# Two attentions of one fused kernel: VectorE's normalisation moved three batches ahead, and the value matmuls moved behind the score unit

## The chip, the core and the metric

The kernel runs on one core of one Trainium2 chip. The metric is device time in microseconds (us); less is better. TensorE is called PE here (its weight loads, which run beside its matmuls, PEld), VectorE is DVE, ScalarE is ACT, GpSimd is POOL and SyncE is SP. Each engine works off its own instructions in order and waits on semaphores for the others.

## The reference

Four residual layers over `x` of 16 batches x 112 queries x 256 columns, with a context of 375 rows x 192 columns for each batch. The change touches the first and the third.

```python
x = x + _L0_xattn_ref(_layernorm(x), ctx_768, ctx_768, ...)   # 16 heads of 16
x = x + _L0_ffn_ref(_layernorm(x), ...)                       # mixture of experts
x = x + _L1_xattn_ref(_layernorm(x), ctx_768, ...)            # 16 heads of 64
x = x + _L1_ffn_ref(_layernorm(x), ...)
# layer 1
Qp = query @ Wq + bq; K = _l2norm(key @ Wk + bk); V = value @ Wv + bv; Q = _l2norm(Qp)
attn = softmax(einsum('bhqd,bhkd->bhqk', Q, K) * SCALE)
x = einsum('bhqk,bhkd->bhqd', attn, V) @ Wo + bo + Qp         # then a layernorm of it
# layer 3
q = query @ w_q; k, v = split(context @ w_kv, 2)
attn = softmax(einsum('bhqd,bhkd->bhqk', q, k) * SCALE)
return einsum('bhqk,bhkd->bhqd', attn, v) @ w_out + b_out
```

## The kernel before

The layers run one after another, and each engine's order is the order in which its part of the code is written. Products that must be exact are split in a high and a low fp16 half (`_hi` by ACT out of PSUM, `_lo` by DVE as the rest), and three products of halves take the place of one.

**First attention (`attention0_heads`).** It runs twice, for 8 batches each. For each batch DVE scales the rows of `q` and `k` by their norms (`norm`: one instruction into `qn`, three into `kn`), PE turns them (`transposes`, 8 matmuls against the identity), ACT and DVE copy the halves out, POOL spreads `q` over the heads (`spread`), and PE computes six score units (`unit`), which ACT turns into exponentials. Then PE multiplies with the values (`values`, four quads), turns the result back (`back`), and projects it (`project`); DVE adds the projection to `qp` (`residual`). A body of batch b holds the scores of b+1, the transposes of b+2 (right behind the first score unit of b+1) and the output of b-1. There is one `qn` and one `kn`, so `norm(b)` waits until the transposes of b-1 are done, and the transposes of b wait for `norm(b)`. The bodies 2 to 5 are a hardware loop of two turns, the others are written out.

**Second attention (`attention1`).** For each batch there are 16 heads. For head h PE does the following, in this order:

- `transposes` (T): three matmuls that turn the normalised probabilities of head h into one PSUM bank, `ps_pt`. They wait until DVE has normalised head h, and until ACT has copied head h-1 out of that bank (`p_out`, into `pT`).
- at an even head `scores` (S): the scores of the heads h+4 and h+5, six matmuls that each use half of PE's rows, two side by side.
- at head `Y_AT` = 4 `project`, the output product of batch b-1, 24 matmuls.
- `piece` (P): the h-th of 16 pieces of the next batch's projections. 0 and 3 are queries (24 short matmuls), 1, 2 and 4 to 9 keys (5 matmuls of 375 columns), 10 to 15 values (5 of 512).
- at an odd head `values` (V): 12 matmuls for the heads h-3 and h-2, each on half of PE's columns, out of `pT` into `ps_o`.

`ps_o` holds four pairs of heads. After pair 3 and pair 7 ACT copies its high half out (`o_hi`), DVE the low one (`o_lo`), and the next V waits for `o_lo`. At head h ACT does in order: the high half of piece h-1 (none for value pieces), `p_out(h)`, the exponentials of head h+3 (an ACTIVATE and a read of its sum), and at some heads `o_hi`. DVE does: the normalisation of head h+1, the low half of piece h-1, at even heads the maxima of h+4 and h+5, and at some heads `o_lo` and the residual.

Of the kernel before, what the change touches and what calls it, by code (L numbers as in the profile page):

```python
# [48 lines left out]
HALF = BATCH // 2  # L49
# [19 lines left out]
HPAIRS = H1 // 2  # L69
# [15 lines left out]
def wait(eng, sem, value):  # L85

    if isinstance(value, int) and value <= 0:
        return
    eng.wait_ge(sem, value)
# [10 lines left out]
def one(i):  # L100
    return bass.ds(i, 1)
# [546 lines left out]
def attention0_heads(g, a, half):  # L648
# [8 lines left out]
    s = {n: g.sem(f"{name}_{n}") for n in names}  # L657
# [4 lines left out]
    with ExitStack() as tmp:  # L662
# [21 lines left out]
        T_AT, BACK_AT, O_AT, Y_AT = 0, 1, 3, 4  # L684
        VALUES_AT = {1: 0, 2: 1, 3: 2, 5: 3}

        def past(b):
            return not isinstance(b, int) or b > 0

        def loop(eng, body, before):  # L690
            before()
            for b in range(2):
                body(b, b, True, True)
            with eng.Fori(1, HALF // 2 - 1) as turn:
                for u in range(2):
                    body(turn * 2 + u, u, True, True)
            body(HALF - 2, 0, True, False)
            body(HALF - 1, 1, False, False)

        with g.block() as block:  # L700
            @block.sync
# [8 lines left out]
            @block.vector  # L710
            def _(dve):
                v = nc.vector

                def norm(b):

                    wait(dve, s["transposed"], b)
                    v.tensor_scalar(qn[:, :], a.qp[:, b + first, :], a.rq[:, one(b + first)], None,
                                    ALU.mult).then_inc(s["normed"], 1)
                    for t in range(KT):
                        v.tensor_scalar(kn[:, t, :], a.k[:, b * KT + t, :], a.rk[:, one(b * KT + t)], None,  # L720
                                        ALU.mult).then_inc(s["normed"], 1)

                def lo_parts(b, u):
                    dve.wait_ge(s["t_hi"], b + 1)
                    wait(dve, s["masked"], 2 * b)
                    v.tensor_tensor(qT[1][:, :, :], ps_q, qT[0][:, :, :], ALU.subtract).then_inc(s["t_lo"], 1)
                    for i in range(G0):
                        v.tensor_tensor(kT[u][1][:, i, :], ps_k[i], kT[u][0][:, i, :], ALU.subtract).then_inc(s["t_lo"], 1)

                def copy_out(b):  # L730

                    dve.wait_ge(s["pv"], b + 1)
                    wait(dve, s["back"], b)
                    v.tensor_copy(wide[:, :], ps_o).then_inc(s["copied"], 1)

                def heads_out(b):

                    dve.wait_ge(s["back"], b + 1)
                    v.reciprocal(rden[:, :], ps_back[:, :, HD0]).then_inc(s["o"], 1)
                    dve.wait_ge(s["o"], 2 * b + 1)  # L740
                    v.tensor_tensor(on[:, :].rearrange("p (h d) -> p h d", d=HD0), ps_back[:, :, 0:HD0],
                                    rden[:, :].unsqueeze(2).broadcast_to([NQ, H0, HD0]), ALU.mult).then_inc(s["o"], 1)

                def o_lo(b):
                    dve.wait_ge(s["o_hi"], b + 1)
                    v.tensor_tensor(oT[1][:, :, :], ps_ot, oT[0][:, :, :], ALU.subtract).then_inc(s["o_lo"], 1)

                def measure(b):

                    v.bn_stats(g.stats[:, b + first, :], a.qp[:, b + first, :]).then_inc(s["measured"], 1)  # L750

                def residual(b):
                    if past(b):
                        dve.wait_ge(s["zb"], 2 * b)
                    dve.wait_ge(s["y"], b + 1)
                    z = a.qp[:, b + first, :]
                    v.scalar_tensor_tensor(z, ps_y, UNSCALE, z, ALU.mult, ALU.add).then_inc(s["z"], 1)
                    if past(b):
                        measure(b - 1)

                def before():
                    for b in range(2):
                        norm(b)
                        lo_parts(b, b)

                def body(b, u, ahead1, ahead2):
                    if ahead2:
                        norm(b + 2)
                    if past(b):
                        copy_out(b - 1)  # L770
                    if ahead2:
                        lo_parts(b + 2, u)
                    if past(b):
                        heads_out(b - 1)
                        o_lo(b - 1)
                        residual(b - 1)
                    if not ahead1:
                        copy_out(b)
                        heads_out(b)
                        o_lo(b)  # L780
                        residual(b)

                loop(dve, body, before)
                dve.wait_ge(s["zb"], 2 * HALF - 1)
                measure(HALF - 1)
                dve.wait_ge(s["measured"], HALF)
# [832 lines left out]
def attention1(g, ln):  # L1619
# [3 lines left out]
    with ExitStack() as here:  # L1623
# [20 lines left out]
        s = {n: g.sem("a1_" + n) for n in names}  # L1644
# [2 lines left out]
        vv = [sbuf(g, here, f"a1_v{u}", [KW, KT, INNER]) for u in range(2)]  # L1647

        qT = [pair(g, here, f"a1_qT{u}", [P, HPAIRS, NQ]) for u in range(2)]
        P_BUFS, T_BUFS = 8, 4  # L1650
        pf = [sbuf(g, here, f"a1_p{i}", [NQ, NK]) for i in range(P_BUFS)]
        pT = [sbuf(g, here, f"a1_pT{i}", [KW, KT * NQ]) for i in range(T_BUFS)]
        neg_max = [sbuf(g, here, f"a1_max{i}", [NQ, 2]) for i in range(4)]
# [17 lines left out]

            return max(pieces.index(("q", j // 4)), pieces.index(("k", j)))

        Y_AT, EXPS_AHEAD = 4, 3
        turns = [t for i in range(PIECES) for t in (["y"] if i == Y_AT else []) + [i]]

        def bank(u, what):
# [30 lines left out]
        def following(b, u, h):  # L1708

            return (b, u, h) if h < H1 else (b + 1, 1 - u, h - H1)  # L1710
# [8 lines left out]
        with g.block() as block:  # L1719
# [26 lines left out]
            def _(pe):  # L1746
# [112 lines left out]
                def body(b, u, more):  # L1859
                    for h in range(H1):  # L1860
                        transposes(b, u, h)
                        if h % 2 == 0 and (more or h + 4 < H1):
                            scores(*following(b, u, h + 4))
                        if h == Y_AT and not (isinstance(b, int) and b == 0):
                            project(b - 1, 1 - u)
                        if more:
                            piece(b + 1, 1 - u, h)

                        if h % 2 and h > 1:
                            values(b, u, (h - 3) // 2)  # L1870
                        elif h == 1 and not (isinstance(b, int) and b == 0):
                            values(b - 1, 1 - u, HPAIRS - 1)
                    if not more:
                        values(b, u, HPAIRS - 1)
                        project(b, u)

                loop(pe, before, body)
# [2 lines left out]
            def _(act):  # L1880
# [19 lines left out]
                def p_out(b, h):  # L1900
                    n = b * H1 + h
                    act.wait_ge(s["transposed"], n + 1)
                    wait(act, s["pv"], b * HPAIRS + h // 2 - 1)
                    nc.scalar.activation(pT[h % T_BUFS][:, :], ps_pt, ACT.Copy).then_inc(s["p_out"], 1)  # L1904

                def o_hi(b, half):
# [11 lines left out]
                def body(b, u, more):  # L1918
                    for h in range(H1):
                        last_piece(b, u, h, more, piece)  # L1920
                        p_out(b, h)
                        if more or h + EXPS_AHEAD < H1:
                            exps(*following(b, u, h + EXPS_AHEAD))
                        if h == 9:
                            o_hi(b, 0)
                        if h == 1 and not (isinstance(b, int) and b == 0):
                            o_hi(b - 1, 1)
                    if not more:
                        o_hi(b, 1)
# [4 lines left out]
            def _(dve):  # L1934
# [61 lines left out]
                def body(b, u, more):  # L1996
                    for h in range(H1):
                        if more or h + 1 < H1:
                            normalise(*following(b, u, h + 1))
                        last_piece(b, u, h, more, piece)  # L2000
                        if h % 2 == 0 and (more or h + 4 < H1):
                            maxima(*following(b, u, h + 4))
                        if h == 9:
                            o_lo(b, 0)
                        if not (isinstance(b, int) and b == 0):
                            if h == 1:
                                o_lo(b - 1, 1)
                            if h == Y_AT:
                                residual(b - 1, 1 - u)
                    if not more:  # L2010
                        o_lo(b, 1)
                        residual(b, u)
                    elif not (isinstance(b, int) and b == BATCH - 2):
                        context_lo(g, dve, c, b + 2, u)
# [262 lines left out]
```

## Time and profile before

| what | us |
|---|---|
| median of 3 runs (lowest, highest) | 1503.13 (1501.86, 1507.01) |
| the profiled execution's own time | 1501.63 |
| its span, first to last instruction | 1499.9 |
| first attention, heads of batches 0 to 7, and 8 to 15 | about 85 to 160, and 222 to 310 of the span |
| second attention | about 780 to 1355 of the span |

The profile shows one execution. Its span is 1.7 us shorter than its time, and its time is 1.5 us below the median. A stage's cost is read from its own stretch, since the stages share no engine time.

### The profile page before, as it was taken

What the parts mean: (1) busy time and instruction counts of PE and PEld (TensorE: products, weight loads), DVE (VectorE), ACT (ScalarE), POOL (GpSimd) and SP (SyncE); (2) the same over time, 40 slices, a digit from 0 to 9 for tenths busy, and PEclk for the clock granted to TensorE, in tenths of its full rate; (3) what the DMA queues carried; (4) which work ended last, traced back from release to release, by engine and by line L of the source; (5) the groups of instructions that cost most, each with busy time, mean ns of one, the idle gap of its engine ahead of it and who ended that gap; (6) DMA issues with size and microseconds to landing.
All of it is one profiled execution on the core that took longest, in us unless ns stands there. A gap on an engine that the chain in (4) does not pass through costs nothing. (4 is left out here: it accounts for less than half of the span.)

```text
span 1499.9 us, 35579 instructions
## 1 busy us (share of the span) xinstructions
PE 1245.6 (83%) x12272; PEld 927.9 (62%) x12273; DVE 986.1 (66%) x2202; ACT 799.1 (53%) x2034; POOL 247.8 (17%) x263
## 2 busy tenths in 40 slices
PE   3978679926696999995269999999999999986786
PEld 2645445525686888884146777777777777763465
DVE  5844373376884555554677776777777777766998
ACT  2566246624694444441146555555555555555985
POOL 1145224440530111111010000000000000000133
PEclk9989889965898999997589999999999999997887
DMA  6011201107675555664500000000000000001000
GB/s 178 1 41 43 94 24 29 42 23 211 203 236 188 208 211 213 222 222 143 142 21 12 12 12 11 10 10 10 10 10 11 10 10 0 1 1 60 1 26 25
DMA packets 52310, 110.19 MB, mean 73 GB/s; under 512 B 5786, under 2 KB 28068, under 8 KB 51732
## 3 DMA queue, kind: packets, MB, share of 16 engines
q1 hardware_dynamic: 49012, 100.84, 21.1%
q0 software_dynamic: 3216, 8.28, 1.5%
q8 instruction: 49, 0.80, 0.2%
q14 instruction: 33, 0.27, 0.1%
HBM read 50.78 MB, written 14.71 MB: 44 GB/s over the span
## 5 line engine op out<-in xcount | busy, mean ns | idle before, releaser
L1904 ACT ACTIVATE a_pT<-psum 125x336 f32<-125x336 f32 x256 | 115.2, 450 | 144.9 <-PE psum L1819 144.7
L1953 DVE TENSOR_REDUCE a_max<-psum 112x2 f32<-112x750 f32 x128 | 119.8, 936 | 65.3 <-PE psum L1808 65.3
L1896 ACT ACTIVATE a_p<-psum,a_max 112x375 f32<-112x375 f32 x256 | 146.5, 573 | 8.0 <-DVE a_max L1953 6.9
L1497 ACT ACTIVATE m_xn<-psum,m_b 128x128 f32<-128x128 f32 x280 | 80.1, 369 | 129.1 <-PE psum L1420 124.8
L1819 PE MATMUL psum<-ident,a_p 112*125 112x112 f32 x768 | 137.0, 287 | 6.1 <-DVE a_p L1963 4.6
L1819 PEld LDWEIGHTS psum<-ident,a_p 112*125 112x125 f32 x768 | 110.1, 188 | 36.1 <-DVE a_p L1963 7.6
L1963 DVE TENSOR_SCALAR a_p<-a_p,a_recips 112x375 f32<-112x375 f32 x256 | 112.2, 440 | 5.0
L1833 PE MATMUL psum<-a_pT,a_v 125*64 125x112 f32 x1536 | 101.7, 267 | 0.0
L1889 ACT ACTIVATE a_kT_hi<-psum 128x375 f16<-128x375 f32 x128 | 62.2, 486 | 73.5 <-PE psum L1791 73.5
L804 ACT ACTIVATE a0h_p<-psum 125x896 f32<-125x896 f32 x96 | 86.2, 923 | 28.4 <-PE psum L894 27.9
L1735 POOL TENSOR_TENSOR a_base<-xs,a_bo 112x256 f32<-112x256 f32 x16 | 13.6, 853 | 529.6 <-DVE xs L1980 529.6
L1833 PEld LDWEIGHTS psum<-a_pT,a_v 125*64 125x64 f32 x1536 | 74.4, 136 | 37.9 <-ACT a_pT L1904 18.3
L1589 DVE CAST m_h_hi<-m_xn 128x512 f16<-128x512 f32 x70 | 29.9, 427 | 81.2 <-ACT m_xn L1497 78.6
L1947 DVE SCALAR_TENSOR_TENSOR a_kT_lo<-psum,a_kT_hi 128x375 f16<-128x375 f32 x128 | 69.6, 544 | 12.3 <-ACT a_kT_hi L1889 12.3
L1437 PE MATMUL psum<-m_w_hi,m_h_hi 128*128 x280 | 76.6, 274 | 0.0
L1437 PE MATMUL psum<-m_w_hi,m_h_lo 128*128 x280 | 76.3, 273 | 0.0
L1437 PE MATMUL psum<-m_w_lo,m_h_hi 128*128 x280 | 76.3, 272 | 0.0
L323 PE MATMUL psum<-ident,ln_xn 112*128 112x112 f32 x96 | 22.6, 404 | 62.9 <-DVE ln_xn L300 62.9
L1357 POOL DMA_INDIRECT m_outs<-m_out,m_xn x35 | 33.6, 960 | 234.7 <-DVE m_out L1581 232.2
L1944 DVE TENSOR_SCALAR a_v<-psum 125x512 f32<-125x512 f32 x96 | 65.7, 684 | 6.2 <-PE psum L1794 6.2
L2085 PE MATMUL psum<-f_w_hi,f_h_hi 128*112 128x256 f16 x128 | 38.7, 303 | 24.4 <-DVE f_out L2212 20.1
L323 PEld LDWEIGHTS psum<-ident,ln_xn 112*128 112x128 f32 x96 | 16.4, 219 | 68.3 <-DVE ln_xn L300 68.3
(301 smaller groups left out, 3784.0 us busy)
## 6 DMA issues: line engine op xcount, KB each, us to landing
m_raw<-m_w_in SPq DMA_DIRECT2D x72, 256.0 KB, 3.5
xT_hi<-m_w_hi SPq DMA_DIRECT2D x18, 512.0 KB
xT_lo<-m_w_lo SPq DMA_DIRECT2D x18, 512.0 KB
m_raw<-m_w_hi SPq DMA_DIRECT2D x17, 512.0 KB, 2.9
m_raw<-m_w_lo SPq DMA_DIRECT2D x17, 512.0 KB, 3.8
a0h_vb<-a_v SPq DMA_DIRECT2D x16, 421.9 KB
a0kv_ctx<-ctx_in SPq DMA_DIRECT2D x16, 375.0 KB, 7.4
a_ctx<-ctx_in SPq DMA_DIRECT2D x16, 375.0 KB, 3.0
```

The source lines that it names most:

```text
L804: nc.scalar.activation(pf[u][:, t, i * HG * NQ:(i + 1) * HG * NQ].rearrange("p (j c) -> p j c", j=2), psum[0:KW, 2 * (k % 2):2 * (k % 2) + ...
L1437: last = nc.tensor.matmul(psum[:, B_DOWN + u, 0:D], hh[u][h][:, k, 0:P], w2_part(wt, e, k), start=k == 0 and i == 0, stop=k == FT - 1 and ...
L1497: last = nc.scalar.activation(br[half][:, f * P:(f + 1) * P], psum[:, 2 * u + half, f * P:(f + 1) * P], ACT.Relu, bias=m.b1[:, e, half * H ...
L1819: last = nc.tensor.transpose(ps_pt[:, t * NQ:(t + 1) * NQ], p[:, t * KW:(t + 1) * KW], g.ident[0:NQ, 0:NQ])
L1833: last = nc.tensor.matmul(ps_o[r * HD1:(r + 1) * HD1, j % HALF_P, :], vv[u][:, t, h * HD1:(h + 1) * HD1], pT[h % T_BUFS][:, t * NQ:(t + 1) ...
L1889: nc.scalar.activation(hi, ps, ACT.Copy, scale=piece_parts(i, u)[1]).then_inc(s["piece_hi"], 1)
L1896: nc.scalar.activation(pf[h % P_BUFS][:, :], psum[0:NQ, h % 4, 0:NK], ACT.Exp, bias=neg_max[h // 2 % 4][:, h % 2:h % 2 + 1], accum_out=sum ...
L1904: nc.scalar.activation(pT[h % T_BUFS][:, :], ps_pt, ACT.Copy).then_inc(s["p_out"], 1)
L1944: v.tensor_scalar(out, ps, scale, None, ALU.mult).then_inc(s["piece_lo"], 1)
L1947: v.scalar_tensor_tensor(out, ps, scale, hi, ALU.mult, ALU.subtract).then_inc(s["piece_lo"], 1)
L1953: v.tensor_reduce(neg_max[h // 2 % 4][:, :], psum[0:NQ, first:first + 2, 0:NK], AX.X, ALU.max, negate=True).then_inc(s["max"], 1)
L1963: v.tensor_scalar(p, p, recips[j % 4][:, h % 2:h % 2 + 1], None, ALU.mult).then_inc(s["normed"], 1)
```

## The change

In the first attention `norm(b + 3)` now stands in body b, behind `o_lo(b - 1)` and ahead of `residual(b - 1)`; before, `norm(b + 2)` was the first thing of body b. All bodies are written out, on every engine. In the second attention V moves from the end of odd heads to even heads, right behind S, and works on the heads h-4 and h-3. `pT` gets 8 buffers in place of 4 for that, the projection moves from head 4 to 6, and `o_hi` and `o_lo` move from the heads 1 and 9 to 3 and 11.

```diff
         def loop(eng, body, before):
             before()
-            for b in range(2):
-                body(b, b, True, True)
-            with eng.Fori(1, HALF // 2 - 1) as turn:
-                for u in range(2):
-                    body(turn * 2 + u, u, True, True)
-            body(HALF - 2, 0, True, False)
-            body(HALF - 1, 1, False, False)
+            for b in range(HALF):
+                body(b, b % 2, b + 1 < HALF, b + 2 < HALF)
...
                     for b in range(2):
                         norm(b)
                         lo_parts(b, b)
+                    norm(2)
 
                 def body(b, u, ahead1, ahead2):
-                    if ahead2:
-                        norm(b + 2)
                     if past(b):
                         copy_out(b - 1)
                     if ahead2:
...
                         heads_out(b - 1)
                         o_lo(b - 1)
+                    if b + 3 < HALF:
+                        norm(b + 3)
+                    if past(b):
                         residual(b - 1)
...
-        P_BUFS, T_BUFS = 8, 4
+        P_BUFS = T_BUFS = 8
...
-        Y_AT, EXPS_AHEAD = 4, 3
+        Y_AT, EXPS_AHEAD = 6, 3
...
                         transposes(b, u, h)
                         if h % 2 == 0 and (more or h + 4 < H1):
                             scores(*following(b, u, h + 4))
+
+                        if h % 2 == 0 and h >= 4:
+                            values(b, u, (h - 4) // 2)
+                        elif h % 2 == 0 and not (isinstance(b, int) and b == 0):
+                            values(b - 1, 1 - u, HPAIRS - 2 + h // 2)
                         if h == Y_AT and not (isinstance(b, int) and b == 0):
                             project(b - 1, 1 - u)
                         if more:
                             piece(b + 1, 1 - u, h)
 
-                        if h % 2 and h > 1:
-                            values(b, u, (h - 3) // 2)
-                        elif h == 1 and not (isinstance(b, int) and b == 0):
-                            values(b - 1, 1 - u, HPAIRS - 1)
                     if not more:
-                        values(b, u, HPAIRS - 1)
+                        for j in range(HPAIRS - 2, HPAIRS):
+                            values(b, u, j)
                         project(b, u)
...
-                    wait(act, s["pv"], b * HPAIRS + h // 2 - 1)
+                    wait(act, s["pv"], b * HPAIRS + h // 2 - 3)
...
-                        if h == 9:
+                        if h == 11:
                             o_hi(b, 0)
-                        if h == 1 and not (isinstance(b, int) and b == 0):
+                        if h == 3 and not (isinstance(b, int) and b == 0):
                             o_hi(b - 1, 1)
```

The order of `o_lo` on DVE moves with that of `o_hi`.

DVE in the first attention, from the turning of the heads of batch 0 on; before (`a0h_on` is the divided head output, `a0h_oT_lo` the `o_lo`, `a_qp<-psum` the residual, `a0h_qn` and `a0h_kn` the normalisation, `a0h_wide` the copy-out of the next batch):

```order
L741 TENSOR_TENSOR a0h_on<-psum,a0h_rden 112x256
L746 TENSOR_TENSOR a0h_oT_lo<-psum,a0h_oT_hi 128x224
L757 SCALAR_TENSOR_TENSOR a_qp<-psum,a_qp 112x256
L694 UNCONDITIONAL_BRANCH
L694 ISA
L717 ISA
L717 TENSOR_SCALAR a0h_qn<-a_qp,a_rq 112x256
```

The same place after the change:

```order
L736 TENSOR_TENSOR a0h_on<-psum,a0h_rden 112x256
L741 TENSOR_TENSOR a0h_oT_lo<-psum,a0h_oT_hi 128x224
L712 TENSOR_SCALAR a0h_qn<-a_qp,a_rq 112x256
L715 TENSOR_SCALAR a0h_kn<-a_k,a_rk 125x256 x3
L752 SCALAR_TENSOR_TENSOR a_qp<-psum,a_qp 112x256
L729 COPY a0h_wide<-psum 128x448
```

The four normalising instructions have passed the residual, and the loop's branch and register instructions are gone.

PE in the second attention, one pair of heads with key pieces, before (`ident,a_p` is T, `a_kT,a_qT` S, `a_ctx,a_wkv` P, `a_pT,a_v` V):

```order
L1819 MATMUL psum<-ident,a_p 125x112 x3
L1808 MATMUL psum<-a_kT_hi,a_qT_hi 112x375 x2
L1808 MATMUL psum<-a_kT_lo,a_qT_hi 112x375 x2
L1808 MATMUL psum<-a_kT_hi,a_qT_lo 112x375 x2
L1791 MATMUL psum<-a_ctx_hi,a_wkv_hi 128x375
...
L1791 MATMUL psum<-a_ctx_st,a_wkv_lo 128x375
L1819 MATMUL psum<-ident,a_p 125x112 x3
L1791 MATMUL psum<-a_ctx_hi,a_wkv_hi 128x375
...
L1791 MATMUL psum<-a_ctx_st,a_wkv_lo 128x375
L1833 MATMUL psum<-a_pT,a_v 64x112 x6
```

The same pair after the change:

```order
L1816 MATMUL psum<-ident,a_p 125x112 x3
L1805 MATMUL psum<-a_kT_hi,a_qT_hi 112x375 x2
L1805 MATMUL psum<-a_kT_lo,a_qT_hi 112x375 x2
L1805 MATMUL psum<-a_kT_hi,a_qT_lo 112x375 x2
L1830 MATMUL psum<-a_pT,a_v 64x112 x6
L1788 MATMUL psum<-a_ctx_hi,a_wkv_hi 128x375
...
L1788 MATMUL psum<-a_ctx_st,a_wkv_lo 128x375
L1816 MATMUL psum<-ident,a_p 125x112 x3
L1788 MATMUL psum<-a_ctx_hi,a_wkv_hi 128x375
...
L1788 MATMUL psum<-a_ctx_st,a_wkv_lo 128x375
```

V stands between S and a piece now, and between the odd head's T and the next even head's T there is one piece and nothing else.

## Rows read from the trace of the kernel before

**Rows 1.** Windows view, second attention: us, then busy us (x instructions) of each engine, clock.

```profile
780.00:1355.00 575.00, 565.28 (x5220) 401.72 (x5216) 409.88 (x851) 332.67 (x951) 24.64 (x42) 1.00 0.03 9
```

**Rows 2.** Waits of 86 to 160 us: who waited for whom, total us, times, longest.

```profile
PE psum L876 <- DVE a0h_kn L720: 5.2, 4, 1.4
```

**Rows 3.** The same view, 222 to 310 us.

```profile
PE psum L876 <- DVE a0h_kn L720: 5.3, 4, 1.4
```

**Rows 4.** Timeline of PE, first attention: start, us, engine, line, operation [idle before <-releaser].

```profile
99.43 0.35 PE L894 MATMUL psum<-a0h_qm_hi,a0h_kT_lo 64*125 64x448 f16 x2
99.72 0.32 PE L876 MATMUL psum<-ident,a0h_qn 112*128 112x112 f32 x1
...
109.11 0.35 PE L894 MATMUL psum<-a0h_qm_hi,a0h_kT_lo 64*125 64x448 f16 x2
110.75 0.31 PE L876 MATMUL psum<-ident,a0h_qn 112*128 112x112 f32 x1 [1.28 <-DVE a0h_kn L720]
```

**Rows 5.** Timeline of DVE, first attention, at the turn of two batches.

```profile
117.27 0.39 DVE L746 TENSOR_TENSOR a0h_oT_lo<-psum,a0h_oT_hi 128x224 f16<-128x224 f32 x1 [2.19 <-ACT a0h_oT_hi L810]
119.28 0.42 DVE L757 SCALAR_TENSOR_TENSOR a_qp<-psum,a_qp 112x256 f32 x1 [1.62 <-PE psum L936]
...
119.96 0.83 DVE L717 TENSOR_SCALAR a0h_qn<-a_qp,a_rq 112x256 f32 x1
120.71 0.87 DVE L720 TENSOR_SCALAR a0h_kn<-a_k,a_rk 125x256 f32 x3
```

**Rows 6.** Timeline of PE, second attention: one pair of heads with key pieces.

```profile
1012.27 0.58 PE L1819 MATMUL psum<-ident,a_p 112*125 112x112 f32 x3
1012.78 0.37 PE L1808 MATMUL psum<-a_kT_hi,a_qT_hi 64*112 64x375 f16 x2
...
1013.40 0.33 PE L1791 MATMUL psum<-a_ctx_hi,a_wkv_hi 128*128 128x375 f16 x1
...
1014.21 0.48 PE L1819 MATMUL psum<-ident,a_p 112*125 112x112 f32 x3
1014.52 0.32 PE L1791 MATMUL psum<-a_ctx_hi,a_wkv_hi 128*128 128x375 f16 x1
...
1015.41 0.80 PE L1833 MATMUL psum<-a_pT,a_v 125*64 125x112 f32 x12
```

**Rows 7.** Timeline of PE, first attention: scores, then value matmuls.

```profile
93.65 0.35 PE L894 MATMUL psum<-a0h_qm_hi,a0h_kT_lo 64*125 64x448 f16 x2
93.93 0.78 PE L907 MATMUL psum<-a0h_p,a0h_vb 125*32 125x112 f32 x24
```

**Rows 8.** Timeline of ACT, second attention, the odd head of rows 6.

```profile
1014.41 0.49 ACT L1889 ACTIVATE a_kT_hi<-psum 128x375 f16<-128x375 f32 x1 [0.51 <-PE psum L1791]
1014.79 0.44 ACT L1904 ACTIVATE a_pT<-psum 125x336 f32<-125x336 f32 x1
...
1015.67 0.49 ACT L1889 ACTIVATE a_kT_hi<-psum 128x375 f16<-128x375 f32 x1
```

**Rows 9.** Timeline of all engines, end of the last batch of the second attention.

```profile
1343.63 0.45 ACT L1904 ACTIVATE a_pT<-psum 125x336 f32<-125x336 f32 x1 [0.36 <-PE psum L1819]
...
1344.20 0.29 PEld L1819 LDWEIGHTS psum<-ident,a_p 112*125 112x125 f32 x2 [0.78 <-issue]
```

**Rows 10.** Timeline of all engines, second attention: halves of the head outputs.

```profile
1001.62 0.54 ACT L1909 ACTIVATE a_oT_hi<-psum 128x448 f16<-128x448 f32 x1 [0.47 <-PE psum L1833]
...
1002.20 0.62 DVE L1968 TENSOR_TENSOR a_oT_lo<-psum,a_oT_hi 128x448 f16<-128x448 f32 x1 [1.28 <-ACT a_oT_hi L1909]
```

**Rows 11.** Timeline of PE, second attention: a query piece up to the value matmuls.

```profile
1003.75 0.26 PE L1782 MATMUL psum<-xT_hi,a_wq_hi 128*128 x2
...
1005.03 0.80 PE L1833 MATMUL psum<-a_pT,a_v 125*64 125x112 f32 x12
```

**Rows 12.** Timeline of PE, second attention: a value piece up to the value matmuls.

```profile
1027.05 0.38 PE L1794 MATMUL psum<-a_wkv_hi,a_ctx_hi 128*125 128x512 f16 x1
...
1028.22 0.80 PE L1833 MATMUL psum<-a_pT,a_v 125*64 125x112 f32 x12
```

More of the change, by code:

```diff
@@ L2002, in body @@
                             maxima(*following(b, u, h + 4))
-                        if h == 9:
+                        if h == 11:
                             o_lo(b, 0)
                         if not (isinstance(b, int) and b == 0):
-                            if h == 1:
+                            if h == 3:
                                 o_lo(b - 1, 1)
```

## The prediction

> **What bounds the kernel now.** I read the windows view first, then the waits of each stage, then the timelines of PE, DVE and ACT. In the second attention PE is busy for 565.28 of 575.00 us at the full granted clock, 2.4 GHz (1.00), while DVE has 409.88 and ACT 332.67 [rows 1]: time comes only from what PE spends, or loses, between its matmuls. In the first attention the waits view shows PE held by the normalisation (`a0h_kn`): 5.2 us in 4 waits in the first pass, 5.3 in 4 in the second, 1.4 at most [rows 2, 3]. The timeline gives the place. Where the transposes of b+2 find `norm` done, they start 0.29 us after the last scores of the unit ahead (99.43 to 99.72); in the four bodies of the old hardware loop it is 1.64 us (109.11 to 110.75) [rows 4].
>
> **Part 1, the normalisation.** A stalled body loses 1.64 - 0.29 = 1.35 us, eight bodies 10.8 us (the waits view's direct idle time is 10.5). DVE begins `norm` only behind the residual, and the residual waits for the projection. Ahead of that residual DVE stands idle for 1.62 us [rows 5]. `norm` takes from 119.96 to 120.71 + 0.87 = 121.58, also 1.62 us [rows 5]. Put into that gap it ends when the residual could begin: hidden, with no margin. What if it ran over? The residual, with POOL's bias and the `z` count behind it, would come later by as much. PE waits for `z` at the next transposes. The residual is issued at 119.28 and is 0.42 long [rows 5], so `z` stands at 119.70; the transposes of that body would come at 110.75 + (109.11 - 99.72) + 0.29 = 120.43 [rows 4]. 0.7 us are to spare, so an overrun below that costs nothing. Without any cover at all `norm` would cost its 1.62 us in each body, which is the old stall again. The next limit is already in the trace: the body at 99.72 has a batch to turn, one to score and one to finish, and does not wait; it takes 9.39 us up to 109.11, and no engine holds PE in it. I take -10.8 us, between -10.8 and 0. Writing out the loop removes branches and register instructions on every engine; the bodies that were written out before run at the pace just named, so I price it at nothing, some tenths either way.
>
> **Part 2, the value matmuls: what is saved.** I compare starts in one pair of heads [rows 6]. T takes 0.31 us when a piece stands ahead of it (14.21 to 14.52), and 0.51 when V does (12.27 to 12.78). A piece ahead of T takes 0.81 (13.40 to 14.21), the same piece ahead of V 0.89 (14.52 to 15.41). So at each change between full-array matmuls and those on half of the rows or columns PE loses 0.08 us at the end of the old group, and the first weights of the new group are not loaded early, which costs T another 0.12. S to V is such a change too, from half rows to half columns. The first attention has that very pair: the last scores to V take 0.28 us [rows 7], scores to a full T 0.29 [rows 4]; I take it as one ordinary change. Four changes for a pair of heads (T-S, S-P, P-V, V-T) become three (T-S, S-V, V-P). The odd piece goes from 0.89 to 0.81, the even T from 0.51 to 0.39 (0.31 and the 0.08 of T-S). The gain is 0.20 us a pair, 1.6 us for the eight pairs of a batch, 24 us for 15 batches. Bounds: 0, if S-V costs as much as S-P and P-V together, and 0.20.
>
> The Trainium skill, TensorEngine Tiling (Array Packing), section Tiling Modes, says under Key Properties that a change of tiling mode, not of the tile alone, drains TensorE. TensorE: Matmul & The Clock Gate, section Single matmul latency, puts a drain at about 175 ns; by that the estimate is 120 x 0.175 = 21 us in place of 24. The trace agrees in kind: 0.20 us for a change with its weight load.
>
> **Part 2, what it costs.** V was cover. Between the odd head's T and the next even head's T there is now one piece only, and in that time ACT must copy the one PSUM bank out. `p_out` starts 0.58 us after T (14.21 to 14.79), because the high half of the piece before (14.41) is ahead of it in ACT's queue [rows 6, 8]. From its start to the weight load of the T that waits for it are 0.57 us (1343.63 to 1344.20) [rows 9]. So the even T loads at 1.15 after the odd T and, not loaded early any more, ends 0.51 later, at 1.66. Unhindered it would end at 0.31 + 0.81 + 0.39 = 1.51. The loss is 0.15 us at each odd key piece with a key or query piece ahead of it: the heads 1, 5, 7 and 9, so 0.60 a batch. The query piece at head 3 (1003.75 to 1005.03 [rows 11], less the 0.08: 1.20 us) and the value pieces (1027.05 to 1028.22 [rows 12], 1.09) are long enough to hide 1.15.
>
> The second cost is `ps_o`. V of pair 0 waits for `o_lo` of the batch before, and V of pair 4 for that of pair 3. `o_hi` still comes behind `p_out` and an exponential, and these stand a head later than V does now. From `p_out` to the instruction behind its exponential are 0.88 us (14.79 to 15.67 [rows 8]). From `o_hi` to `o_lo` 0.58, and `o_lo` takes 0.62 [rows 10]; with 0.05 to reach PE (ACT's end at 1002.16 to DVE's start at 1002.20, rounded up) that is 1.25. At head 3: 0.58 + 0.88 + 1.25 = 2.71 us after T, while V of pair 0 could start at 0.31 + 1.20 + 0.39 + 0.62 (S [rows 6]) = 2.52. Loss 0.19. At head 11 the piece ahead is a value piece, no high half of it stands in ACT's queue, and `p_out` starts somewhat sooner; V of pair 4 could start at 0.31 + 1.09 + 0.39 + 0.62 = 2.41, the wait ends at 2.71 or up to 0.1 sooner: I take 0.25. Together 0.60 + 0.19 + 0.25 = 1.04 us a batch, 15.6 us for 15. Bounds: 0, if PE takes up the slack elsewhere, and twice that, if ACT falls behind once more.
>
> The last batch has no pieces. From its odd T to its even T there would be the bare 0.58 + 0.57 = 1.15 us, of which T itself fills 0.51: at most 0.64 x 8 pairs = 5.1 more. Some of its pairs are bare already (PE's loads idle for 0.78 ahead of such a T [rows 9]), so I take 2, between 0 and 5.1.
>
> The eight buffers of `pT` remove no wait that shows, and the projection two heads later waits for an `o_lo` that is three heads old; both cost nothing. DVE has 0.71 and ACT 0.58 of this stage [rows 1], so both keep up with a batch that is 2 per cent shorter.
>
> **Sum.** -10.8 - 24 + 15.6 + 2 = -17.2 us. Against the profiled execution's 1501.63 that is 1484.4; the median lies 1.5 above that execution, so 1486 for the median. A difference of 0.3 per cent, 4.5 us, is about what a measurement of this kernel can tell from no change.
>
> **The rivals.**
> - *The waits eat the whole saving of the second attention* (0.20 a pair taken and lost, 2 us for the last batch): 1501.6 - 10.8 + 2 = 1492.8, with the median's 1.5 1494. For it: 0.15 of 0.20 is lost already in half of the pairs. Against it: value pieces are long enough. A rule of the Trainium skill points this way: TensorEngine Tiling (Array Packing), section PSUM Bottleneck, says that packing speeds up TensorE but not the copies out of PSUM, which may then be the limit. Chance 0.20.
> - *No wait of the second attention shows*, since ACT has slack: -10.8 - 24, 1467 and 1468 for the median. For it: ACT is busy for 0.58 of the stage. Against it: the 0.57 us from copy to load are a chain, not a load. Chance 0.11.
> - *The other side, slower*: S to V costs as much as the two changes that it replaces. Then nothing is saved and the waits stay: -10.8 + 15.6 + 2 = +6.8, 1508 and 1510 for the median. It decides from a saving below 0.02 us a pair on (15 x (1.04 - 8 x 0.02) + 2 - 10.8 = +4.4, that is 0.3 per cent). Against it stands the 0.28 of rows 7 [rows 7]. Chance 0.06.
> - *The stall of the first attention only changes its name*, the transposes wait for `z` or the projection in place of `norm`: 1501.6 - 6.4 = 1495, 1497 for the median. Against it: the body that does not wait [rows 4]. Chance 0.05.
>
> **How the numbers follow.** The forecast has 0.58, with a range of its own from 1478 to 1493. The range for all takes in the two nearer rivals and goes to 1498 above and halfway to the rival without waits below, 1474; outside stay the slower rival and most of the one without waits. Faster by over 0.3 per cent (below 1498.6) are the forecast (0.58), the rival without waits (0.11), 0.17 of the one whose waits eat the saving and 0.03 of the last: 0.89. What is left of those two, 0.05, is within 0.3 per cent, and the slower rival gives 0.06.
>
> **What would show it.** Right: no PE wait on `a0h_kn` in either pass, a period of about 9.7 in place of 11.0 us for those bodies, `norm` ahead of the residual on DVE; in the second attention pairs with value pieces shorter by about 0.2 us, odd pieces of 0.81 ahead of T, key pairs shorter by less than 0.1, new PE waits on ACT's `a_pT` and on `a_oT_lo`. Wrong: transposes that wait for `a_qp`; S-V gaps much above 0.28; an even T that starts far later than 1.15 after the odd one, because an exponential stands ahead of `p_out`.

## The result and the profile after

The changed kernel takes 1488.65 us (median of 6 runs, 1486.23 to 1496.17) beside 1503.59 of the kernel before: a ratio of 0.9908, interval 0.9882 to 0.9934. A second set gave 1489.12 beside 1501.91, 0.9917 (0.9900 to 0.9934). That is 13 to 15 us; 1486.0 was predicted, with 1474 to 1498 as its range. The profiled execution took 1493.83 us (span 1492.0). It is one of the longer ones, and the runs go with the granted clock: 1496.17 at a mean of 0.910, 1486.23 at 0.918. So I compare stretches inside the traces, not spans.

**First attention.** DVE where two batches meet, after (answers to [rows 5]):

```profile
106.77 0.39 DVE L741 TENSOR_TENSOR a0h_oT_lo<-psum,a0h_oT_hi 128x224 f16<-128x224 f32 x1 [2.38 <-ACT a0h_oT_hi L807]
107.07 0.34 DVE L712 TENSOR_SCALAR a0h_qn<-a_qp,a_rq 112x256 f32<-112x256 f32 x1
107.33 0.87 DVE L715 TENSOR_SCALAR a0h_kn<-a_k,a_rk 125x256 f32<-125x256 f32 x3
108.59 0.42 DVE L752 SCALAR_TENSOR_TENSOR a_qp<-psum,a_qp 112x256 f32<-112x256 f32 x1 [0.39 <-PE psum L933]
```

The normalisation stands ahead of the residual and takes 1.13 us, from 107.07 to 108.20, where [rows 5] had 1.62; the residual still waits for PE, so 0.39 of the gap is left. PE at the next transposes (answers to [rows 4]):

```profile
109.63 0.35 PE L891 MATMUL psum<-a0h_qm_hi,a0h_kT_lo 64*125 64x448 f16 x2
109.91 0.32 PE L873 MATMUL psum<-ident,a0h_qn 112*128 112x112 f32 x1
```

They start 0.28 us after the last scores. The waits of PE in 86 to 160 us are now these, none of them on `a0h_kn` (answers to [rows 2]):

```profile
PE psum L891 <- ACT a0h_p L801: 1.7, 3, 1.0
PE psum L914 <- DVE a0h_wide L729: 0.7, 1, 0.7
```

From transposes to transposes the eight bodies take 9.68 us each; before they took 11.02 to 11.11.

**Second attention.** A stretch as long as that of [rows 1], windows view:

```profile
770.00:1345.00 575.00, 559.01 (x5237) 409.82 (x5235) 411.88 (x845) 321.88 (x950) 25.30 (x43) 0.99 0.03 9
```

PE, a pair of heads with key pieces (answers to [rows 6]): P, T of the odd head, P, T of the even head, S, V.

```profile
973.68 0.33 PE L1788 MATMUL psum<-a_ctx_hi,a_wkv_hi 128*128 128x375 f16 x1
...
974.49 0.48 PE L1816 MATMUL psum<-ident,a_p 112*125 112x112 f32 x3
974.81 0.32 PE L1788 MATMUL psum<-a_ctx_hi,a_wkv_hi 128*128 128x375 f16 x1
...
975.66 0.55 PE L1816 MATMUL psum<-ident,a_p 112*125 112x112 f32 x3
976.14 0.37 PE L1805 MATMUL psum<-a_kT_hi,a_qT_hi 64*112 64x375 f16 x2
...
976.76 0.41 PE L1830 MATMUL psum<-a_pT,a_v 125*64 125x112 f32 x4
```

From start to start the odd piece now takes 0.85 us and the even T 0.48 (before 0.89 and 0.51). A pair with value pieces, then the wait of pair 4 for `o_lo`:

```profile
983.14 0.48 PE L1816 MATMUL psum<-ident,a_p 112*125 112x112 f32 x3
983.45 0.38 PE L1791 MATMUL psum<-a_wkv_hi,a_ctx_hi 128*125 128x512 f16 x1
...
984.53 0.48 PE L1816 MATMUL psum<-ident,a_p 112*125 112x112 f32 x3
984.94 0.37 PE L1805 MATMUL psum<-a_kT_hi,a_qT_hi 64*112 64x375 f16 x2
...
985.56 0.80 PE L1830 MATMUL psum<-a_pT,a_v 125*64 125x112 f32 x12
```

```profile
980.01 0.48 PE L1816 MATMUL psum<-ident,a_p 112*125 112x112 f32 x3
980.42 0.37 PE L1805 MATMUL psum<-a_kT_hi,a_qT_hi 64*112 64x375 f16 x2
...
981.28 0.80 PE L1830 MATMUL psum<-a_pT,a_v 125*64 125x112 f32 x12 [0.18 <-DVE a_oT_lo L1967]
```

Here the odd value piece takes 1.08 (1.17 in [rows 12]), T 0.41 and S to V 0.62; at pair 4 S to V takes 0.86, 0.24 of it the wait. The projections show the sum of it: before they follow each other at 36.23 us, after at 35.80 and 35.72 in turn, 0.47 less. At both ends of this stage that is not so: the section on the prediction comes to it.

### The profile page after: what moved, and what is told of

The parts are those of the page before. It is cut to its first block and busy times, and to the rows that moved or that the text cites. A ratio compares the mean times of both kernels' runs of the same rounds, so it can differ in the third digit from the quotient of the medians.

```text
span 1492.0 us, 35293 instructions
## 1 busy us (share of the span) xinstructions
PE 1241.0 (83%) x12272; PEld 938.1 (63%) x12273; DVE 983.8 (66%) x2202; ACT 789.2 (53%) x2034; POOL 243.6 (16%) x263
## 5 line engine op out<-in xcount | busy, mean ns | idle before, releaser
L1816 PEld LDWEIGHTS psum<-ident,a_p 112*125 112x125 f32 x768 | 114.6, 189 | 39.8 <-DVE a_p L1962 14.3
L1816 PE MATMUL psum<-ident,a_p 112*125 112x112 f32 x768 | 131.1, 279 | 8.4 <-DVE a_p L1962 6.4
L1455 ACT ACTIVATE m_w_hi<-m_raw 128x512 f16<-128x512 f32 x72 | 44.4, 630 | 32.7 <-DMA m_raw<-m_w_in 28.3
```

Of the source, the lines that this page charges most:

```text
L1816: last = nc.tensor.transpose(ps_pt[:, t * NQ:(t + 1) * NQ], p[:, t * KW:(t + 1) * KW], g.ident[0:NQ, 0:NQ])
```

## The experiments

"Period" is that of a batch of the second attention, "last" the time between the last two projections, both from the trace; ratios are to the kernel before in the same set. In the changed kernel, e2, e6 and e8 to e11 the granted clock stood at its lower level for a part of "last" (the section on the prediction shows it), and in the other kernels it did not.

| kernel | median, us | ratio (interval) | period | last |
|---|---|---|---|---|
| before | 1501.9 to 1504.2 | 1 | 36.23 | 19.71 |
| changed, second set | 1489.12 | 0.9917 (0.9900 to 0.9934) | 35.76 | 20.05 |
| e1 first part only | 1493.72 | 0.9932 (0.9908 to 0.9955) | 36.23 | 19.71 |
| e2 second part only | 1501.90 | 0.9986 (0.9975 to 0.9997) | 35.74 | 20.06 |
| e3 loop written out only | 1499.79 | 0.9973 (0.9960 to 0.9985) | 36.23 | 19.70 |
| e4 V behind the odd T | 1495.92 | 0.9950 (0.9932 to 0.9967) | 35.69 | 19.72 |
| e5 copies a head sooner | 1477.48 | 0.9840 (0.9821 to 0.9860) | 35.32 | 18.06 |
| e6 copy-out first | 1493.12 | 0.9940 (0.9925 to 0.9956) | 35.89 | 21.16 |
| e7 pieces together | 1483.60 | 0.9878 (0.9860 to 0.9896) | 35.38 | 18.07 |
| e8 normalising thrice | 1496.23 | 0.9955 (0.9938 to 0.9972) | 35.76 | 20.05 |
| e9 e5, e6 and the last batch | 1479.65 | 0.9860 (0.9842 to 0.9879) | 35.14 | 21.87 |
| e10 first part and e4 | 1483.40 | 0.9875 (0.9856 to 0.9893) | 35.69 | 21.07 |
| e11 e5 and e6 | 1482.04 | 0.9864 (0.9845 to 0.9882) | 35.15 | 20.54 |

**The two parts apart (e1, e2).** The kernel before with only the edits of the one function or of the other.

> The kernel before with the first attention's part alone. Theory: the eight stalls of the transposes on the normalisation go, 8 x 1.35 to 1.43 us as the trace of after has them, so 11 us below the kernel before (1492.5 beside 1503.6), and the second attention keeps its period of 36.23 us. Rival (the bodies gain less, since the stall only changes its name): 6 us or less. Rival (the second attention gave most of the 15 us): about 5.

> The kernel before with the second attention's part alone. Theory: a batch of 35.76 us in place of 36.23, so 15 x 0.47 = 7 us gained, and some 2.7 us lost in the last batch, whose pairs have no pieces: 4.4 us below the kernel before (1499.2 beside 1503.6). Rival (the saved changes between tile shapes are worth 0.20 us a pair and no wait shows): 24 us. Rival (the waits for ACT take all of it): 0 to +2.

The first part alone gives 10.2 us by its ratio, the second 2.1 (0.5 to 3.8), where 4.4 was expected. The traces are near it: 8 x 1.38 = 11.0 us in the first attention of e1, and in e2, from the first scores to the last projection of the second, 567.83 us in place of 570.60. (In e1 that stretch, whose code is unchanged, takes 573.12: the clock falls to its lower level for a while near its start.) Both rivals of e2 fall.

**Only the loop written out (e3).**

```diff
-            for b in range(2):
-                body(b, b, True, True)
-            with eng.Fori(1, HALF // 2 - 1) as turn:
...
+            for b in range(HALF):
+                body(b, b % 2, b + 1 < HALF, b + 2 < HALF)
```

> The kernel before with the loop of the first attention written out on every engine, and nothing else: the normalisation stays where it was. Theory: the place of the normalisation makes the gain, so this one gives nothing (within 1 us), and the transposes still wait 1.2 to 1.4 us for the normalisation in eight bodies. Rival: branches and register instructions of the hardware loop are what makes those bodies slow; then most of the 11 us show here.

Missed: it gives 4.1 us (2.3 to 6.0), and I had priced this at nothing. The bodies take 10.65 us, the first of each pass 9.89. The transposes still wait, but shorter than in [rows 4]; DVE, then PE:

```profile
115.85 0.42 DVE L752 SCALAR_TENSOR_TENSOR a_qp<-psum,a_qp 112x256 f32<-112x256 f32 x1 [1.51 <-PE psum L931]
...
116.53 0.70 DVE L712 TENSOR_SCALAR a0h_qn<-a_qp,a_rq 112x256 f32<-112x256 f32 x1
117.15 0.86 DVE L715 TENSOR_SCALAR a0h_kn<-a_k,a_rk 125x256 f32<-125x256 f32 x3
```

```profile
118.07 0.32 PE L871 MATMUL psum<-ident,a0h_qn 112*128 112x112 f32 x1 [0.90 <-DVE a0h_kn L715]
```

So in three of the four bodies of a pass 0.4 of the 1.35 to 1.43 us go with the loop, and 1.0 with the normalisation's place; in the first one it is 1.1 and 0.2. Over both passes the loop makes 4.8 of the 11.0 us.

**How much cover is left (e8).** Two more copies of the normalising instructions, into tiles that nobody reads.

```diff
                     if b + 3 < HALF:
                         norm(b + 3)
+                        again(b, 0)
+                        again(b, 1)
                     if past(b):
                         residual(b - 1)
```

> The changed kernel with two more copies of the normalising instructions of a batch, into tiles that nobody reads, between the normalisation and the residual: 8 instructions, 2.3 to 2.5 us. Theory: the first 0.4 us lie in the gap that is left ahead of the residual, 0.85 more are free, since PE asks for the residual only at the next transposes, and the rest, 1.1 us in each of eight bodies, comes back as a wait for z: period 10.8 in place of 9.68, 8 to 9 us above the changed kernel (1498). Rival (PE never waits for the residual): 0. Rival (no margin behind the gap): 1.9 us a body, 15.

Bodies of 10.53 us, 0.85 more than 9.68; eight of them make 6.8, where 8 to 9 was expected. The medians, from two sets, differ by 7.1 from the changed kernel's, the ratios by 5.7. The copies are 2.10 us long (107.01 to 109.11) and not 2.3 to 2.5, so 1.25 of it was free, 0.4 in the gap and 0.85 behind it. PE waits at the place that the theory names, for the residual:

```profile
109.11 0.42 DVE L760 SCALAR_TENSOR_TENSOR a_qp<-psum,a_qp 112x256 f32<-112x256 f32 x1
```

```profile
109.67 0.29 PE L883 MATMUL psum<-ident,a0h_qn 112*128 112x112 f32 x1 [0.81 <-DVE a_qp L760]
```

**V behind the odd T (e4).** The kernel before, with V moved inside the odd head; four changes of tile shape remain.

```diff
+                        if h % 2 and h > 1:
+                            values(b, u, (h - 3) // 2)
...
                         if more:
                             piece(b + 1, 1 - u, h)
-                        if h % 2 and h > 1:
-                            values(b, u, (h - 3) // 2)
```

> The kernel before, but at odd heads the value matmuls stand right behind the transposes and ahead of the piece (they stood behind the piece). Nothing else moves: four buffers, two heads back. Theory: what pays is the number of changes between tile shapes in a pair of heads. Here it is still four (T to S, S to P, T to V, V to P), and the odd T still has V and a piece behind it as cover: no change, period 36.2 (within 0.1). Rival: what pays is that V no longer stands ahead of a T; then the even T starts from loaded weights, the period falls by up to 8 x 0.12 = 1 us and the kernel by up to 15.

My theory falls here: the kernel is 7.5 us faster, more than three times what the second part of the change gives (e2). PE, one pair with key pieces:

```profile
1013.77 0.48 PE L1819 MATMUL psum<-ident,a_p 112*125 112x112 f32 x3
1014.18 0.80 PE L1833 MATMUL psum<-a_pT,a_v 125*64 125x112 f32 x12
1014.91 0.33 PE L1791 MATMUL psum<-a_ctx_hi,a_wkv_hi 128*128 128x375 f16 x1
...
1015.72 0.48 PE L1819 MATMUL psum<-ident,a_p 112*125 112x112 f32 x3
1016.13 0.37 PE L1808 MATMUL psum<-a_kT_hi,a_qT_hi 64*112 64x375 f16 x2
...
1016.74 0.33 PE L1791 MATMUL psum<-a_ctx_hi,a_wkv_hi 128*128 128x375 f16 x1
```

T takes 0.41 both times, the piece behind V 0.81, as behind S. So not every change has the same price. T takes 0.31 between two pieces, 0.10 more when the group that follows has another shape, and 0.10 more when the group that precedes has. A key piece takes 0.08 more when V follows, and no more when it follows S or V itself. Before: 0.31 + 0.89 + 0.73 + 0.51 + 0.62 + 0.81 = 3.87 us a pair; here 0.41 + 0.73 + 0.81 + 0.41 + 0.62 + 0.81 = 3.79, with no wait anywhere. The changed kernel would have 0.31 + 0.81 + 0.41 + 0.62 + 0.73 + 0.81 = 3.69 and has 3.80, since its waits take 0.11.

**A test of these prices (e7).** On e5 and e6 (below), both pieces of a pair behind the odd T.

```diff
-                        if more:
-                            piece(b + 1, 1 - u, h)
+                        if more and h % 2:
+                            for i in (h - 1, h):
+                                piece(b + 1, 1 - u, i)
```

> The changed kernel with the copies of the head outputs one head sooner, ACT's copy-out ahead of the high half, and both pieces of a pair behind the odd head's T: T, S, V, T, P, P. No T lacks cover, and there are three changes of tile shape in a pair. Theory from the run with V behind T (what costs is a T next to a group of another shape, 0.10 us at each side, and a piece ahead of V, 0.08; a piece behind S or V costs nothing): the T between V and P takes 0.41, so a pair with key pieces takes 0.41 + 0.62 + 0.73 + 0.41 + 0.81 + 0.81 = 3.79 us, as in that run, and the batch 35.7 us. Rival (the number of changes counts, wherever they are): 3.69 us for such a pair, a batch of 34.8 us.

PE, the T between V and a piece, and the two pieces up to the next T:

```profile
966.32 0.58 PE L1816 MATMUL psum<-ident,a_p 112*125 112x112 f32 x3
966.73 0.32 PE L1788 MATMUL psum<-a_ctx_hi,a_wkv_hi 128*128 128x375 f16 x1
...
968.33 0.48 PE L1816 MATMUL psum<-ident,a_p 112*125 112x112 f32 x3
```

T 0.41, the pieces 0.80 each: 3.77 us a pair, near the 3.79 of the prices, and not 3.69. Beside e11, from which it differs in this alone, the period is 0.23 longer. At 35.38 it is below the 35.7 expected. Pairs with value pieces take 4.33 in place of e4's 4.42: a value piece takes 1.13 behind S or V and 1.08 behind T or a piece, which the prices lacked.

**The waits for the head outputs (e5).**

```diff
-                        if h == 11:
+                        if h == 10:
                             o_hi(b, 0)
-                        if h == 3 and not (isinstance(b, int) and b == 0):
+                        if h == 2 and not (isinstance(b, int) and b == 0):
                             o_hi(b - 1, 1)
```

(and `o_lo` on DVE alike.)

> The changed kernel with the two copies of the head outputs one head sooner (2 and 10 in place of 3 and 11). Theory: V of pair 0 and of pair 4 wait 0.24 us each for them; both waits go, 2 x 0.24 x 15 = 7 us below the changed kernel, period 35.3 in place of 35.76. Rival: the copies now stand in ACT's queue ahead of the copy-out of an odd head, whose even T has no cover, and the time comes back there: 0.

The period falls by 0.44 us, and the waits are gone. S and V of pair 4:

```profile
969.79 0.37 PE L1805 MATMUL psum<-a_kT_hi,a_qT_hi 64*112 64x375 f16 x2
...
970.41 0.80 PE L1830 MATMUL psum<-a_pT,a_v 125*64 125x112 f32 x12
```

0.62 us, and the odd key pieces are no longer than in the changed kernel: the rival falls. The whole kernel gains 11.6 us on the changed one, more than the 7 expected. From the first scores to the last projection it is 8.6 (561.40 against 569.96): 5.7 from the period, 2.0 from the last batch. The rest lies outside the second attention, and I can't assign it. It has the lowest median of all, though its interval overlaps those of e9, e10 and e11.

**ACT's order (e6), and more together (e9, e11).**

```diff
-                        last_piece(b, u, h, more, piece)
                         p_out(b, h)
+                        last_piece(b, u, h, more, piece)
```

> The changed kernel with ACT copying the transposed probabilities out before the high half of the piece, where it was behind it. With no high half ahead the copy starts 0.52 us after T (979.13 after 978.61 in the trace of the changed kernel), with one 0.58. Theory (the even T behind an odd key piece waits for this copy, 0.14 us at heads 1, 5 and 9): up to 0.08 of the 0.14 goes, 0.2 us a batch, 3 to 4 us in all. Rival (the high half is then late, its bank comes free late, and PE waits for that): 0 or slower.

e11 is e5 and e6 together; e9 is both and, in the last batch, V at odd heads (and there `o_hi` and `o_lo` stay at head 11):

```diff
-                        if h % 2 == 0 and h >= 4:
+                        if not more and h % 2 and h >= 5:
+                            values(b, u, (h - 5) // 2)
+                        elif more and h % 2 == 0 and h >= 4:
                             values(b, u, (h - 4) // 2)
```

> The changed kernel with both of these, and in the last batch, which has no pieces, V at odd heads again, behind T, as cover for the next T. Theory: 7 + 3.5 us as above, and of the 3.3 us that the last batch loses about 3 come back: 13 us below the changed kernel, 1476 to 1478. Rival (with the waits for the head outputs gone, the odd key pieces wait longer instead): less than 8 us below it.

> The changed kernel with the copies of the head outputs one head sooner and the copy-out ahead of the high half; the last batch as in the changed kernel. Theory: the period of 35.14 us that the run of all three had, and the end of the run with the copies alone (18.06 us between the last two projections in place of 21.87): 2.7 us below the copies alone, 1474 to 1476. Rival (the end of the last batch gets longer from the copy-out's place, not from V's): 1478 or more.

e6 is slower than the changed kernel by 4 us, and not for the reason that the rival had. Its period, 0.13 longer, makes 1.7 of that. The odd key piece does fall from 0.85 to 0.80. But ACT used to do the high half while it waited for T. Now that comes later, and so does `o_hi`, 1.78 us after T in place of 1.46, and V of pair 0 waits longer:

```profile
962.00 0.80 PE L1830 MATMUL psum<-a_pT,a_v 125*64 125x112 f32 x12 [0.48 <-DVE a_oT_lo L1967]
```

The rest of the 4 us lies at the two ends of the stage, where the clock stands at its lower level twice as long as in the changed kernel. With `o_hi` a head sooner the harm of the longer wait is gone, and the period falls to 35.15 (e11, and 35.14 in e9), 0.17 below e5. In e11 the last batch gives it back (20.54 against 18.06), and in e9 the V that I put back at odd heads there did not help: 21.87. So both miss what was expected of them, and e11 comes out where its rival has it, but not by the copy-out's place: the clock is at its lower level in its last batch, and in that of e9, which hides what the orders do there.

**The other way to the same end (e10).** The first part of the change, and e4 for the second.

> The kernel before with the first attention's part of the change and, in the second attention, V between the odd head's T and its piece (two heads back, four buffers). If the two gains add up, 10.5 + 8.3 = 19 us below the kernel before, so 5 us below the changed kernel; the period of a batch is 35.69 us.

0.9875, or 18.8 us below the kernel before: the gains of e1 (10.2) and e4 (7.5) add up, and with four buffers it is faster than the changed kernel.

## Why the prediction was right, and where it was not

**The normalisation, -10.8.** Right in place and in sum: 11.0 us in the trace, 10.2 by e1's ratio. Two of its parts were wrong. The normalisation was said to fill the gap with no margin. That came from its 1.62 us in [rows 5], where it ran beside two additions of POOL, of the bias and to `xs`:

```profile
119.92 0.72 POOL L847 TENSOR_TENSOR a_qp<-a_qp,a_bo 112x256 f32 x1 [2.87 <-DVE a_qp L757]
120.60 1.56 POOL L850 TENSOR_TENSOR xs<-xs,a_beta 112x256 f32 x1
```

Ahead of the residual POOL is idle and the normalisation takes 1.13, and 1.25 us were free (e8; I had counted on 0.7 behind the gap, and 0.85 are there). The Trainium skill, GPSIMD Engine Reference, section 1. Specifications, says that GpSimd shares its SBUF interfaces with VectorE, whose instructions in a 2-port performance mode or with two SBUF inputs contend with it. The trace agrees in kind, with 0.83 us for `a0h_qn` beside the bias addition and 0.34 without; in which mode it runs, no run here shows. And writing out the loop was priced at nothing, while e3 shows 4.1 us. The sum held because the body that I took as the mark, 9.39 us from transposes to transposes, was one of those already written out, so that the comparison had both effects in it; that was luck.

**The saving in the second attention, 0.20 a pair.** 0.18 without waits (3.87 to 3.69), 0.19 in pairs with value pieces (4.47 to 4.28), 0.14 in the pair whose odd piece is a query piece (4.27 to 4.13, its T takes 0.47): the size was right, and S to V costs nothing over its 0.62, as [rows 7] had it. The reason was too simple. I charged each change of shape alike; e4 and e7 show that T pays on both sides and a key piece only ahead of the change. Half of the 0.18 is to be had with four changes. By the rule that I weighed, TensorEngine Tiling (Array Packing) in the Trainium skill, section Tiling Modes, Key Properties (a change of mode drains TensorE), read as one price for each change, e4 would be as slow as the kernel before, with as many changes; the trace has it 0.08 us a pair faster, and the measured starts decide.

**The costs, 1.04 a batch.** The odd key pieces with their T cost 0.11 at heads 1, 5 and 9 and 0.19 at head 7 (0.90 and 0.51 there), 0.52 in all; 0.60 was predicted. V of pair 0 waits 0.24 and 0.14 in turn, 0.19 as predicted, V of pair 4 0.24 (0.25). At head 7 it is DVE that is late, which the prediction did not have:

```profile
971.04 0.73 DVE L1962 TENSOR_SCALAR a_p<-a_p,a_recips 112x375 f32<-112x375 f32 x1
```

This normalisation takes 0.41 elsewhere. Here it runs beside POOL's addition behind the residual (970.79 to 971.52), which came to this place with the projection; to move that was priced at nothing. With the saving of 4 x 0.18 + 3 x 0.19 + 0.14 that makes -0.48 a batch where -0.56 was predicted; the periods show -0.47.

**The ends, +2: the step that failed.** The prediction gave the second attention -8.4 for 15 batches and +2 for the last: -6.4. The traces of before and e2 have -2.8 (570.60 to 567.83), and that of the changed kernel only -0.6 (569.96). In e2 the 13 periods from the first projection to the last but two give -6.1; the two ends together lose 3.3 (the first projection comes 3.27 later, being two heads later in the program, and the last two intervals do not get shorter, 53.15 against 53.09), where my terms for them made +0.9. Of the 2.4 us between the two, 1.5 is the clock, which I had not seen; the other 0.9 no run takes apart. Windows of the end of the last batch, before, after and e5 (the column ahead of the last two is the granted clock):

```profile
1330.00:1343.00 13.00, 11.45 (x115) 8.63 (x111) 8.16 (x19) 7.98 (x24) 0.73 (x1) 1.00 0.01 2
1343.00:1350.00 7.00, 4.42 (x50) 3.52 (x51) 1.81 (x5) 3.17 (x9) 0.00 (x0) 1.00 0.00 0
```

```profile
1324.00:1336.00 12.00, 7.93 (x78) 5.86 (x76) 6.71 (x17) 6.76 (x20) 0.72 (x1) 1.00 0.00 0
1336.00:1342.00 6.00, 4.65 (x42) 3.88 (x42) 0.53 (x1) 1.50 (x4) 0.00 (x0) 0.72 0.01 3
```

```profile
1308.00:1320.00 12.00, 8.79 (x88) 6.91 (x87) 5.85 (x14) 6.41 (x19) 0.72 (x1) 1.00 0.00 0
1320.00:1325.40 5.40, 3.47 (x46) 2.72 (x45) 1.53 (x4) 2.01 (x6) 0.00 (x0) 1.00 0.01 3
```

After, whose last two intervals are those of e2 (53.13), PE is busy for 7.93 of 12 us (with V behind S, nothing stands between the odd T and the next, and pair 4 waits 1.10 us for `o_lo`), and then the clock falls to its lower level, 1.2 GHz, for a while: V takes 1.35 us where the same V takes 0.80 in e5, the next T 0.97 against 0.58, the last two V 1.99 against 1.41, some 1.5 us. In e11 the second stretch (1321 to 1328) is granted 0.50, and its 2.5 us lie there. Why the clock falls in e11 and not in e5, whose last batch runs alike up to then, stays open. The order of the stage alone does not decide it: e4 and e10 have the same second attention and run alike up to there, and the clock falls in e10 only (e4, then e10; "last" is 19.72 and 21.07).

```profile
1329.64:1341.64 12.00, 9.71 (x94) 6.79 (x94) 6.72 (x17) 8.52 (x24) 0.00 (x0) 1.00 0.01 2
1341.64:1344.14 2.50, 1.75 (x27) 1.40 (x27) 0.12 (x1) 1.00 (x2) 0.00 (x0) 1.00 0.00 0
```

```profile
1312.50:1324.50 12.00, 9.72 (x94) 6.80 (x94) 6.73 (x17) 8.54 (x24) 0.00 (x0) 1.00 0.00 1
1324.50:1327.00 2.50, 2.50 (x23) 2.31 (x25) 0.00 (x0) 0.45 (x1) 0.00 (x0) 0.50 0.03 7
```

At the start of the stage it is the same. In the changed kernel the clock falls 4.8 us behind the first scores, in e2 it does not, with the same work ahead; the first projection comes 1.1 us later than in e2 for it (after, then the same stretch of e2):

```profile
777.00:780.00 3.00, 3.00 (x30) 2.96 (x29) 2.64 (x6) 0.98 (x3) 0.00 (x0) 0.50 0.03 5
```

```profile
785.03:788.03 3.00, 2.96 (x35) 2.23 (x35) 2.96 (x6) 2.03 (x7) 0.00 (x0) 1.00 0.00 0
```

The changed kernel's other 1.0 us over e2 lies in its periods, most of it in the one long wait that ends this section.

**The sum.** In the changed kernel's own trace the two stages give 11.0 and 0.6 us, together 11.6 of the 17.2 forecast, while the medians give 13 to 15. The rest lies outside the stages that the change touches: the kernel's two traces reach the second attention 772.18 and 767.52 us in, with the same first attention. That the median came within 3 us of 1486 is in part luck.

**The rivals.** The whole saving eaten (1494), no wait showing (1468), S to V at the price of two changes (1510) and a stall that only changes its name (1497) are each refuted: by the period of 35.76, by the waits that e5 takes away, by S to V at 0.62, and by e1. The first of them was near in time all the same: the second attention as a whole gave 2.8 us in e2 and 0.6 in the changed kernel, since the ends and the clock took back what the periods save.

One wait comes from both parts together. In the fourth batch of the changed kernel one normalisation takes 1.57 us (0.73 in other batches), and a T waits 0.78 us for it:

```profile
898.68 1.57 DVE L1962 TENSOR_SCALAR a_p<-a_p,a_recips 112x375 f32<-112x375 f32 x1
900.31 0.58 PE L1816 MATMUL psum<-ident,a_p 112*125 112x112 f32 x3 [0.78 <-DVE a_p L1962]
```

The long normalisation is in every kernel whose first loop is written out, e1, e3 and e10 too, and in none that keeps the loop (before, e2, e4). While it runs, POOL does its addition and two casts (898.43 to 900.04). Where V still stands between the odd T and the next, as in e1, e3 and e10, that batch is only 0.1 to 0.2 us longer; with one piece there it is about 0.8 longer. How the first loop decides it stays open.

## What to carry to other kernels

Price a change of tile shape by what stands on each side of it, and read the starts in an order that the kernel does not have yet from a run, since the same number of changes can cost more or less. When work is moved out from between two others, ask which copies were hidden behind it, and move these by as much: one head for `o_hi` and `o_lo` was worth 5.7 us in the periods, where the second part itself gives 6.1. Read the ends of a stage apart from its periods: the granted clock fell there in some kernels and not in others that ran alike up to then, so one trace of an end proves little.

## What the runs showed of the hardware

- One normalising instruction of 112 x 256 takes 0.34 us with POOL idle, and 0.83 where POOL's bias addition had begun 0.04 us ahead of it; that addition takes 0.72 both times. POOL's addition to `xs` takes 0.73 alone and 1.56 where the three instructions into `a0h_kn` begin 0.11 us behind it; these take 0.87 both times.
- A hardware loop on all engines, written out, gave 0.4 us in six bodies (11.05 to 10.65) and 1.1 in two (11.03 to 9.89), in a stage where PE waits for DVE in each of these bodies. Which of the loop's instructions cost it, no run takes apart.
- The granted clock fell from 2.4 to 1.2 GHz at the end of a stage in e10 and not in e4, with the same instructions and PE busy for 9.72 and 9.71 of the 12 us ahead.
